# Down products of a tree layer and an expert layer with the inner units as the stationary operand, in an eight-core transformer stack

## Chip, cores and metric

The kernel runs on all 8 cores of one Trainium2 chip. Each core takes 4 of the 32 sequences (128 tokens of 128 channels each) through the whole stack by itself; the cores exchange nothing. The metric is the device time of the slowest core in microseconds (us).

## Reference

Eight layers follow each other, each as `x = x + layer(layernorm(x))`: attention over a context of 77 keys with 16 heads (twice), a tree layer after the first and an expert layer after the second, slot attention, a gated layer, attention without heads, and a mixing layer. The change touches the two of these that have a product from inner units back to the 128 channels:

```python
# tree layer: 8 trees of 255 nodes
logits = x @ W_in.T + b_in                       # W_in 2040 x 128
decisions = logits > 0
acts = silu(logits)
dmap = ...                                       # 1 on the path from the root that the decisions choose
out = (acts * dmap) @ W_out.T                    # W_out 128 x 2040

# expert layer: 16 experts of 64 units, 4 chosen per token, and a shared one of 128 units
hid = relu(x @ W1.T) ** 2
out = sum over experts of cw * (hid @ W2.T)  +  relu(x @ Ws1.T) ** 2 @ Ws2.T
```

## The kernel before

Everything is float32 except small masks in bfloat16. The 4 sequences of a core are two pairs `g` = 0 and 1, of 256 tokens each; every layer is pipelined over the two pairs, and layers overlap at their borders. Each engine's instructions stand in an order written out by hand: a layer is a `Phase` with one function per engine (`tensor`, `scalar`, `vector`, `gpsimd`), and engines meet by semaphores alone. The layers are numbered `p` = 0 to 7: the tree layer is 1, the second attention (`x1`) 2, the expert layer 3, slot attention 4.

The stream `x` has tokens on partitions and so is added to and normalised per token. Before a layer, TensorE transposes the normalised stream (`turn`, L277) and ScalarE copies the result to `xnT` (`take_turned`, L284), which has channels on partitions. The end of a layer in the two FFNs is:

- down products (L1135 in the tree layer, L1492 in the expert layer): the stationary operand is a chunk of the down weights, 128 units x 128 channels; the moving operand is the same chunk of units for 256 tokens. The sum over chunks gathers in one PSUM bank per pair, with channels on partitions;
- `take_out` (L290): ScalarE copies the sum to `outT`;
- `turn_back` (L296): TensorE transposes it, one 128x128 piece per sequence;
- `add` (L303): VectorE adds the result to `x` and takes the statistics of the next norm. GpSimd makes the reciprocal deviation from them (`power`, L255 and L260), and VectorE normalises (L268).

A float32 matmul shows in the trace as two records, each with a weight load of its own; a transpose is one record. `L230` (`keep_clock`) are matmuls on zeros with no use for the result, put where TensorE would idle.

Tree layer. A pair has 16 chunks (8 trees x 2), so there are 32 chunks `k`, and 16 steps of two chunks. In step `s` TensorE does the logits of chunks 2s+2 and 2s+3 (L1116), the two counts of step s (L1126, bfloat16: which nodes lie on the chosen path), and the down products of step s-1 (L1135). VectorE takes the decisions of the next step (L1221) and the two masks of this one (L1232); ScalarE the silu (L1187). `count` waits for the masks of the step before, since both use the same banks. Extra work stands at fixed steps: on TensorE `turn_back(0)` at step 9, the transposes of the next layer's input at 12, its query product (L670) at 13; on VectorE `add(0)` at 9, the next normalisation at 11, its part of taking the queries (`take_q_by_vector`, L782) at 14. After step 15 come the attention's first score products (L684) and its softmax on VectorE (L706 on).

Expert layer. A pair has 9 chunks (the shared expert first, then 8 of two experts each): up products (L1462), relu (L1552) and square (L1564) on ScalarE, spread routing weights by a product with a mask (L1481, bfloat16, 48 rows), their multiplication on VectorE (`weigh`, L1619), and the down products (L1492). At its end TensorE transposes the next layer's first pair (L277) and the context of slot attention (L1692), then `turn_back(1)`, and slot attention begins with three `keep_clock`, the context's keys (L1699), four `keep_clock`, its values (L1705), two `keep_clock`, the transposes of pair 1 (L277), a wait for the values' copy on ScalarE (L1722), ten `keep_clock`, and the first query product (L1826).

Of the kernel before, what the change touches and what calls it, by code (L numbers as in the profile page):

```python
# [627 lines left out]
class HeadsAttention(Phase):  # L628
# [177 lines left out]
    def tensor(self, pe):  # L806
# [24 lines left out]
        def sum_values(i, g):  # L831
            j, half = divmod(i, 2)
            if half == 0 and g == 0:
                if j == 0:
                    pe.wait_ge(self.context.v_ready, self.context.v_parts)
                else:
                    pe.wait_ge(self.buf.sums_taken, (SEQS - 1) * self.run + j)
# [234 lines left out]
class TreeFFN(Phase):  # L1072
# [31 lines left out]
    def tensor(self, pe):  # L1104
# [26 lines left out]
        def product(step):  # L1131
            for k in (2 * step, 2 * step + 1):
                g, t, c, m = self.chunk(k)
                pe.wait_ge(self.masked_ready, k + 1)
                nc.tensor.matmul(bank[:, self.OUT[g], cols(0)], w_out[0:m, t, c, :],  # L1135
                                 self.masked[0:m, k % self.BUFFERS, cols(g)],
                                 start=(k % self.PER == 0), stop=((k + 1) % self.PER == 0))\
                    .then_inc(self.product_done, 1)
# [8 lines left out]
        for step in range(self.CHUNKS // 2):  # L1147
# [15 lines left out]
            elif step == 9:  # L1163
                chip.turn_back(pe, self.back, 0, BESIDE)
            elif step == 12:
                chip.turn(pe, self.p + 1, 0, BESIDE)
            elif step == 13:
                self.after.project_q(pe, 0)
# [3 lines left out]
        chip.turn_back(pe, self.back, 1, BESIDE)  # L1172

    def scalar(self, act):
# [16 lines left out]
        def take_out(g):  # L1191
            act.wait_ge(self.product_done, self.PER * (g + 1))
            chip.take_out(act, g, bank[:, self.OUT[g], cols(0)])

        chip.w["tree_in"].wait(act)
        for k in range(self.CHUNKS):
# [5 lines left out]
            elif k == 18:  # L1202
                take_out(0)
            elif k == 27:
                chip.take_turned(act, self.p + 1, 0, BESIDE)
            elif k == 29:
                self.after.take_q_by_act(act, 0)
        chip.load_table(self.next_table)
        self.after.aside.square(act)
        take_out(1)  # L1210

    def vector(self, dve):
# [25 lines left out]
        def add(g):  # L1238
            dve.wait_ge(chip.out_turned, nth(self.back, g))
            chip.add(dve, self.p, g, by_seq(bank[:, BESIDE, cols(0)]))  # L1240
# [4 lines left out]
        for step in range(self.CHUNKS // 2):  # L1245
# [8 lines left out]
            elif step == 9:  # L1254
                add(0)
            elif step == 11:
                chip.normalise(dve, self.p + 1, 0)
            elif step == 14:
# [24 lines left out]
class MoeFFN(Phase):  # L1283
# [170 lines left out]
    def tensor(self, pe):  # L1454
# [31 lines left out]
        def product(g, n):  # L1486
            if n == 0:
                pe.wait_ge(self.squared, self.SQUARES * g + 1)
            elif n % 2:
                pe.wait_ge(self.hidden_ready, self.DOUBLES * g + n // 2 + 1)  # L1490
            k = self.order[n]
            nc.tensor.matmul(bank[:, self.OUT[g], cols(0)], w["w_down"][:, k, :],  # L1492
                             self.units[:, k, cols(g)], start=(n == 0), stop=(n == self.C - 1))\
                .then_inc(self.product_done, 1)
# [39 lines left out]
        pe.wait_ge(self.relu_ready, 2 * self.C)  # L1534
        chip.turn_back(pe, self.back, 0, self.BACK[0])
# [8 lines left out]
        chip.turn_back(pe, self.back, 1, self.BACK[1])  # L1544

    def scalar(self, act):
# [24 lines left out]

        def take_out(g):
# [1296 lines left out]
```

## Time and profile before

| | us |
|---|---|
| median of 3 runs (207.32 to 233.25) | 207.42 |
| the profiled execution itself | 207.11 |
| its span from the first to the last instruction, slowest core | 205.3 |
| spans of the 8 cores | 205.0 to 205.3 |
| granted TensorE clock, mean of each core | 0.997 to 1.000 |

The profiled execution is one run; what lies between its time and its span (1.8 us) is start and end of the program. Matmuls are pipelined and their ends are modelled, so the time that a matmul really takes from its neighbours is read from start to start, or from the chain of waits, which does that reckoning; the mean duration of a record is longer.

### The profile page before, as it was taken

Reading aid. Unit: us, or ns where it says so; the run is one execution under the profiler, and the core shown is the slowest. Engines: PE = TensorE matmul, PEld = TensorE weight load, DVE = VectorE, ACT = ScalarE, POOL = GpSimd, SP = SyncE. Lnnn points to the kernel's source line nnn. Section 1 sums busy time; section 2 is a strip of 40 time slices with the busy share of each in tenths; the row PEclk is TensorE's granted clock in tenths of the full one; section 3 lists DMA queues with packets and bytes.
Section 4 is the critical chain, followed back from the end, with each engine's and each line's share of the span. In section 5 each row is a group of like instructions: output and inputs, shape, how many; then the busy total and the mean of one; then the engine's idle time right before and its main releaser. Section 6 shows DMA issues by size and latency. Waiting matters only on the chain.

```text
span 205.3 us, 3573 instructions; the slowest of 8 cores (205.0 to 205.3 us)
## 1 busy us (share of the span) xinstructions
PE 190.6 (93%) x1164; PEld 151.2 (74%) x1164; DVE 139.8 (68%) x481; ACT 107.4 (52%) x288; POOL 52.2 (25%) x102
## 2 busy tenths in 40 slices
PE   7789998999999978999989999999999998999993
PEld 5568888778888767878866656967878677467773
DVE  2596667596788799887588684357656685786723
ACT  2566657744445845557567513566655641361341
POOL 8354451010010033742010011202203017273120
PEclk9999999999999999999999999999999999999999
DMA  5951995000000000000000000000000000000001
GB/s 104 288 160 33 283 324 186 8 0 0 0 3 0 2 0 3 2 2 0 3 0 2 0 0 3 0 0 0 3 0 2 2 3 0 0 0 3 2 0 51
DMA packets 4546, 7.55 MB, mean 37 GB/s; under 512 B 1763, under 2 KB 3555, under 8 KB 4144
## 3 DMA queue, kind: packets, MB, share of 16 engines
q1 hardware_dynamic: 4528, 7.33, 12.2%
q8 instruction: 9, 0.15, 0.3%
q14 instruction: 9, 0.07, 0.1%
HBM read 6.71 MB, written 0.26 MB: 34 GB/s over the span
## 4 chain that ended last, share of the span: by engine, by line
PE 65%; DVE 20%; ACT 5%; issue 4%; POOL 4%; POOLq 0%; DVEq 0%; ACTq 0%
PE bank L1116 7%; PE bank L1135 6%; PE bank L684 6%; PE bank L851 5%; PE bank L1492 4%; PE bank L821 3%; ACT slots_powers L1963 3%; PE bank L1462 2%; PE bank L2211 2%; PE bank L230 2%; PE bank L277 2%; PE bank L1126 2%; DVE xn L268 2%; PE bank L1826 2%; DVE head_below L706 2%
## 5 line engine op out<-in xcount | busy, mean ns | idle before, releaser
L230 PE MATMUL bank<-idle 128*128 128x256 bf16 x181 | 24.4, 284 | 1.0 <-POOL rms_eps L377 1.0
L255 POOL TENSOR_TENSOR ln_shifted_var<-ln_mean_var,ln_eps 128x2 f32<-128x2 f32 x16 | 3.2, 202 | 72.8 <-DVE ln_mean_var L249 71.4
L230 PEld LDWEIGHTS bank<-idle 128*128 128x128 bf16 x181 | 18.3, 102 | 4.6 <-POOL rms_eps L377 1.0
L1187 ACT ACTIVATE wide<-bank,w_tree_in 128x256 f32<-128x256 f32 (+1 forms) x32 | 13.5, 470 | 13.3 <-DVE tree_decide L1221 13.3
L684 PE MATMUL bank<-x_own_kT,head_qT 128*128 128x308 f32 x64 | 19.4, 427 | 0.9 <-DVE head_below L729 0.6
L951 ACT COPY head_powersT<-bank 128x384 f32<-128x384 f32 (+1 forms) x32 | 13.5, 433 | 12.5 <-PE bank L821 10.1
L851 PE MATMUL bank<-x_placed_v,head_powersT 128*128 128x36 f32 (+1 forms) x140 | 18.2, 269 | 0.0
L851 PEld LDWEIGHTS bank<-x_placed_v,head_powersT 128*128 128x128 f32 (+1 forms) x140 | 17.7, 191 | 0.4
L1116 PE MATMUL bank<-xnT,w_tree_in 128*128 128x256 f32 (+1 forms) x64 | 17.1, 384 | 0.0
L1135 PE MATMUL bank<-wide,w_tree_out 128*128 128x256 f32 (+1 forms) x64 | 16.5, 379 | 0.0
L1232 DVE SCALAR_TENSOR_TENSOR wide<-bank,w_tree_in,wide 128x256 f32<-128x256 f32 (+1 forms) x32 | 14.1, 479 | 1.3 <-PE bank L1126 0.6
L821 PE MATMUL bank<-w_first,head_powers 128*128 128x128 f32 (+1 forms) x70 | 12.3, 280 | 2.0 <-issue 1.1
L684 PEld LDWEIGHTS bank<-x_own_kT,head_qT 128*128 128x128 f32 x64 | 11.1, 190 | 4.0 <-issue 1.3
L268 DVE TENSOR_SCALAR xn<-x_stream,ln_mean_var,ln_rstd 128x128 f32<-128x128 f32 x32 | 9.5, 340 | 5.2 <-POOL ln_rstd L260 5.2
L1116 PEld LDWEIGHTS bank<-xnT,w_tree_in 128*128 128x128 f32 (+1 forms) x64 | 11.4, 189 | 2.3 <-ACT wide L1187 1.0
L1135 PEld LDWEIGHTS bank<-wide,w_tree_out 128*128 128x128 f32 (+1 forms) x64 | 10.9, 190 | 1.0
L821 PEld LDWEIGHTS bank<-w_first,head_powers 128*128 128x128 f32 (+1 forms) x70 | 8.4, 147 | 4.4 <-ACT head_powers L940 1.5
L1221 DVE TENSOR_SCALAR tree_decide<-bank,w_tree_in 128x256 bf16<-128x256 f32 x16 | 7.7, 479 | 5.8 <-PE bank L1116 5.8
L260 POOL TENSOR_TENSOR ln_rstd<-ln_shifted_var,minus_half 128x2 f32<-128x2 f32 x16 | 11.2, 697 | 1.3
L940 ACT ACTIVATE head_powers<-head_below 128x616 f32<-128x616 f32 x14 | 10.1, 721 | 1.7 <-DVE head_below L722 1.0
L1492 PE MATMUL bank<-wide,w_moe 128*128 128x256 f32 x36 | 9.8, 394 | 0.3 <-DVE wide L1619 0.3
L725 DVE TENSOR_REDUCE head_largest<-bank 128x8 f32<-128x616 f32 x8 | 6.4, 798 | 5.2 <-PE bank L684 5.2
(275 smaller groups left out, 423.9 us busy)
## 6 DMA issues: line engine op xcount, KB each, us to landing
w_moe<-in_moe SPq DMA_DIRECT2D x1, 1184.0 KB, 11.5
w_tree_in<-in_tree_in SPq DMA_DIRECT2D x1, 1029.0 KB, 9.5
w_tree_out<-in_tree_out SPq DMA_DIRECT2D x1, 1024.0 KB, 6.2
w_gated<-in_gated SPq DMA_DIRECT2D x1, 584.0 KB, 12.4
w_slots<-in_slots SPq DMA_DIRECT2D x1, 580.0 KB, 7.2
w_masks<-in_masks SPq DMA_DIRECT2D x1, 335.8 KB, 9.9
w_x<-in_x SPq DMA_DIRECT2D x1, 323.5 KB, 6.5
x_stream<-in_x SPq DMA_DIRECT2D x2, 128.0 KB, 4.0
```

The source lines that it names most:

```text
L230: self.nc.tensor.matmul(self.bank[:, bank, cols(0)], self.idle[:, :], self.idle[:, 0:1].broadcast_to([128, PAIR * TOK]), start=True, stop= ...
L260: self.nc.gpsimd.tensor_tensor(out=self.rstd[:, seqs(g)], in0=self.shifted[:, seqs(g)], in1=self.minus_half[:, seqs(g)], op=ALU.pow).then_ ...
L268: last = self.nc.vector.tensor_scalar(self.xn[:, j, :], self.x[:, j, :], self.mean_var[:, j, 0:1], self.rstd[:, j:j + 1], ALU.subtract, AL ...
L684: last = chip.nc.tensor.matmul(chip.bank[:, self.SCORES + quad, 0:QUAD * KEYS], buf.qT[:, quad, seq(j)], self.context.own_kT[:, j, :, :] . ...
L821: last = nc.tensor.transpose(bank[0:m, self.TURNED + g, at * TOK:(at + 1) * TOK], powers[:, 128 * c:128 * c + m], chip.ident[:, :])
L851: last = nc.tensor.matmul(bank[:, self.SUMS, to:to + self.WIDTH].rearrange("p (h d) -> p h d", d=HEAD_DIM + 1), buf.powersT[0:m, part, at ...
L951: nc.scalar.copy(buf.powersT[:, q % QUADS, 0:size], bank[:, self.TURNED + g, 0:size])\
L1116: nc.tensor.matmul(bank[0:m, self.IN + k % self.IN_BANKS, cols(0)], w_in[:, at:at + m], chip.xnT[:, cols(g)], start=True, stop=True)\
L1135: nc.tensor.matmul(bank[:, self.OUT[g], cols(0)], w_out[0:m, t, c, :], self.masked[0:m, k % self.BUFFERS, cols(g)], start=(k % self.PER == ...
L1187: nc.scalar.activation(self.act_of[0:m, k % self.BUFFERS, cols(g)], bank[0:m, self.IN + k % self.IN_BANKS, cols(0)], ACT.Silu, bias=b_in[0 ...
L1232: nc.vector.scalar_tensor_tensor(out=self.masked[0:m, k % self.BUFFERS, cols(g)], in0=bank[0:m, self.COUNT + c, cols(0)], scalar=target[0: ...
L1492: nc.tensor.matmul(bank[:, self.OUT[g], cols(0)], w["w_down"][:, k, :], self.units[:, k, cols(g)], start=(n == 0), stop=(n == self.C - 1))\
```

## The change

The down products swap their operands. The stationary operand is now a chunk of units for one sequence (128 units x 128 tokens), the moving one the down weights (128 columns). A chunk takes two matmuls, one for each sequence of the pair, in place of one. The sum comes with tokens on partitions, so `add` reads it from the bank of the products: all four `take_out` and `turn_back` of the two layers go. `add` waits for the last product. The second attention's first value product waits for the tree layer's last `add`, as it writes the bank that this reads. In the tree layer the extra work moves one step ahead: `add(0)` from step 9 to 8, the normalisation from 11 to 10, the transposes from 12 to 11, the query product from 13 to 12 and what takes the queries from 14 to 13. In the expert layer `add(0)` stands ahead of the pair's weighings in place of between them, and TensorE's wait for the last relu ahead of `turn_back(0)` goes.

```diff
@@ HeadsAttention.tensor, sum_values
                     pe.wait_ge(self.context.v_ready, self.context.v_parts)
+                    if self.follows:
+                        pe.wait_ge(chip.updated, nth(self.p - 1, 1))
@@ TreeFFN.tensor
                 pe.wait_ge(self.masked_ready, k + 1)
-                nc.tensor.matmul(bank[:, self.OUT[g], cols(0)], w_out[0:m, t, c, :],
-                                 self.masked[0:m, k % self.BUFFERS, cols(g)],
-                                 start=(k % self.PER == 0), stop=((k + 1) % self.PER == 0))\
-                    .then_inc(self.product_done, 1)
+                for a, j in enumerate(range(SEQS)[seqs(g)]):
+                    last = nc.tensor.matmul(bank[:, self.OUT[g], seq(a)],
+                                            self.masked[0:m, k % self.BUFFERS, seq(j)],
+                                            w_out[0:m, t, c, :],
+                                            start=(k % self.PER == 0 and a == 0),
+                                            stop=((k + 1) % self.PER == 0 and a == PAIR - 1))
+                last.then_inc(self.product_done, 1)
...
-            elif step == 9:
-                chip.turn_back(pe, self.back, 0, BESIDE)
+            elif step == 11:
+                chip.turn(pe, self.p + 1, 0, BESIDE)
             elif step == 12:
-                chip.turn(pe, self.p + 1, 0, BESIDE)
-            elif step == 13:
                 self.after.project_q(pe, 0)
...
         self.after.scores(pe, 1)
-        chip.turn_back(pe, self.back, 1, BESIDE)
@@ TreeFFN.vector
         def add(g):
-            dve.wait_ge(chip.out_turned, nth(self.back, g))
-            chip.add(dve, self.p, g, by_seq(bank[:, BESIDE, cols(0)]))
+            dve.wait_ge(self.product_done, self.PER * (g + 1))
+            chip.add(dve, self.p, g, by_seq(bank[:, self.OUT[g], cols(0)]))
...
-            elif step == 9:
+            elif step == 8:
                 add(0)
-            elif step == 11:
+            elif step == 10:
                 chip.normalise(dve, self.p + 1, 0)
-            elif step == 14:
+            elif step == 13:
                 self.after.take_q_by_vector(dve, 0)
@@ MoeFFN.tensor
-            nc.tensor.matmul(bank[:, self.OUT[g], cols(0)], w["w_down"][:, k, :],
-                             self.units[:, k, cols(g)], start=(n == 0), stop=(n == self.C - 1))\
-                .then_inc(self.product_done, 1)
+            for a, j in enumerate(range(SEQS)[seqs(g)]):
+                last = nc.tensor.matmul(bank[:, self.OUT[g], seq(a)], self.units[:, k, seq(j)],
+                                        w["w_down"][:, k, :], start=(n == 0 and a == 0),
+                                        stop=(n == self.C - 1 and a == PAIR - 1))
+            last.then_inc(self.product_done, 1)
...
-        pe.wait_ge(self.relu_ready, 2 * self.C)
-        chip.turn_back(pe, self.back, 0, self.BACK[0])
         products(1, 0)
...
         self.after.context.turn_unit(pe)
-        chip.turn_back(pe, self.back, 1, self.BACK[1])
@@ MoeFFN.vector
         self.share_out(dve, step, 1)
+        add(0)
         weigh(1, 0)
         weigh(1, 1)
-        add(0)
         weigh(1, 2)
```

The two `take_out` of each layer on ScalarE go as well, and the mixing layer, the one that keeps them, counts its own from 0 in place of 2. Lines of the changed kernel are two higher than before from the attention's value products on (L1118, L1128 and L1138 for L1116, L1126 and L1135), and 5 lower, later 12, from the expert layer on.

TensorE in the tree layer, steps 9 and the start of 10, before (`wide` are the masked units, `outT` the copied sum):

```order
L1116 MATMUL bank<-xnT,w_tree_in 128x256
L1116 MATMUL bank<-xnT,w_tree_in 127x256
L1126 MATMUL bank<-tree_decide,w_masks 128x256
L1126 MATMUL bank<-tree_decide,w_masks 127x256
L1135 MATMUL bank<-wide,w_tree_out 128x256 x2
L296 MATMUL bank<-w_first,outT 128x128 x2
```

The same place in the changed kernel:

```order
L1118 MATMUL bank<-xnT,w_tree_in 128x256
L1118 MATMUL bank<-xnT,w_tree_in 127x256
L1128 MATMUL bank<-tree_decide,w_masks 128x256
L1128 MATMUL bank<-tree_decide,w_masks 127x256
L1138 MATMUL bank<-w_tree_out,wide 128x128 x4
L1118 MATMUL bank<-xnT,w_tree_in 128x256
```

The two products of 256 columns became four of 128, and the two transposes behind them are gone.

VectorE over steps 14 and 15 of the tree layer, before (`tree_decide` are decisions, `wide` the masks, `head_qT` the taken queries):

```order
L1221 TENSOR_SCALAR tree_decide<-bank,w_tree_in 128x256 [waits tree_counted,tree_logits_ready]
L1232 SCALAR_TENSOR_TENSOR wide<-bank,w_tree_in,wide 128x256 [waits tree_product_done,tree_act_ready,tree_counted]
L1232 SCALAR_TENSOR_TENSOR wide<-bank,w_tree_in,wide 127x256 [waits tree_product_done,tree_act_ready,tree_counted]
L782 TENSOR_SCALAR head_qT<-bank,w_x 32x256 [waits head_q_made]
L782 TENSOR_SCALAR head_qT<-bank,w_x 32x256
```

The same place in the changed kernel, from the end of step 13 on:

```order
L782 TENSOR_SCALAR head_qT<-bank,w_x 32x256 [waits head_q_made]
L782 TENSOR_SCALAR head_qT<-bank,w_x 32x256
L1216 TENSOR_SCALAR tree_decide<-bank,w_tree_in 128x256 [waits tree_counted,tree_logits_ready]
L1227 SCALAR_TENSOR_TENSOR wide<-bank,w_tree_in,wide 128x256 [waits tree_product_done,tree_act_ready,tree_counted]
L1227 SCALAR_TENSOR_TENSOR wide<-bank,w_tree_in,wide 127x256 [waits tree_product_done,tree_act_ready,tree_counted]
```

The queries are now taken ahead of the last decisions and of the masks of step 14, in place of behind them.

TensorE from the last down products of the expert layer to the context's values, before (`slots_ctx_unit` is the normed context):

```order
L1492 MATMUL bank<-wide,w_moe 128x256 x4
L277 MATMUL bank<-w_first,xn 128x128 x2
L1692 MATMUL bank<-w_first,slots_ctx_unit 128x77 x4
L296 MATMUL bank<-w_first,outT 128x128 x2
L230 MATMUL bank<-idle 128x256 x3
L1699 MATMUL bank<-slots_ctx_unitT,w_slots 128x308
L230 MATMUL bank<-idle 128x256 x4
L1705 MATMUL bank<-w_slots,slots_ctx_unitT 77x128 x4
```

The same place in the changed kernel:

```order
L1488 MATMUL bank<-w_moe,wide 128x128 x8
L277 MATMUL bank<-w_first,xn 128x128 x2
L1680 MATMUL bank<-w_first,slots_ctx_unit 128x77 x4
L230 MATMUL bank<-idle 128x256 x3
L1687 MATMUL bank<-slots_ctx_unitT,w_slots 128x308
L230 MATMUL bank<-idle 128x256 x4
L1693 MATMUL bank<-w_slots,slots_ctx_unitT 77x128 x4
```

The transposes with their wait for ScalarE's copy are gone; all else keeps its place.

## Rows read from the trace of the kernel before

**Rows 1.** Part 1 of the page, busy time by engine, and the granted clock.

```profile
PE 190.6 (93%) x1164; PEld 151.2 (74%) x1164; DVE 139.8 (68%) x481; ACT 107.4 (52%) x288; POOL 52.2 (25%) x102
...
PEclk9999999999999999999999999999999999999999
```

**Rows 2.** Chain of waits in steps of the tree layer: start, length, what.

```profile
55.53 0.87 PE bank L1135 x4
56.40 0.86 PE bank L1116 x4
...
58.35 0.22 PE bank L296 x2
58.58 0.86 PE bank L1116 x4
...
60.53 0.95 PE bank L1116 x4
```

**Rows 3.** Part 5 of the page, the down products' groups.

```profile
L1135 PE MATMUL bank<-wide,w_tree_out 128*128 128x256 f32 (+1 forms) x64 | 16.5, 379 | 0.0
...
L1492 PE MATMUL bank<-wide,w_moe 128*128 128x256 f32 x36 | 9.8, 394 | 0.3 <-DVE wide L1619 0.3
```

**Rows 4.** Chain of waits in the mixing layer, matmuls of 128 columns.

```profile
199.39 0.22 PE bank L2601 x2
...
200.28 0.45 PE bank L2610 x4
200.73 0.22 PE bank L2601 x2
```

**Rows 5.** Line 2603: weight loads, ns at least, median and at most.

```profile
L2603 PEld LDWEIGHTS bank<-wide x8: 191/192/192, 199.3 to 201.2; 128*128 128x128 f32 x8
```

**Rows 6.** Chain of waits at the first attention's output product.

```profile
31.96 0.52 PE bank L763 x4
```

**Rows 7.** Timeline at the tree layer's add(0): start, length, engine, line, idle before.

```profile
58.61 0.42 DVE L303 TENSOR_TENSOR x_stream<-bank,x_stream 128x256 f32<-128x256 f32 x1 [0.32 <-PE bank L296]
```

**Rows 8.** Timeline of the tree layer's steps 13 to 15.

```profile
64.58 1.03 PE L1116 MATMUL bank<-xnT,w_tree_in 128*128 128x256 f32 x4
...
65.75 0.88 DVE L1232 SCALAR_TENSOR_TENSOR wide<-bank,w_tree_in,wide 128x256 f32<-128x256 f32 x2
...
66.96 1.02 PE L1116 MATMUL bank<-xnT,w_tree_in 128*128 128x256 f32 x4
...
67.59 0.48 DVE L1221 TENSOR_SCALAR tree_decide<-bank,w_tree_in 128x256 bf16<-128x256 f32 x1 [0.96 <-PE bank L1116]
...
68.14 0.95 DVE L1232 SCALAR_TENSOR_TENSOR wide<-bank,w_tree_in,wide 128x256 f32<-128x256 f32 x2
...
69.12 1.00 DVE L782 TENSOR_SCALAR head_qT<-bank,w_x 32x256 f32<-32x256 f32 x2
69.14 0.13 PEld L1126 LDWEIGHTS bank<-tree_decide,w_masks 127*127 127x127 bf16 x1 [0.31 <-DVE wide L1232]
...
69.30 1.03 PE L1135 MATMUL bank<-wide,w_tree_out 128*128 128x256 f32 x4
```

**Rows 9.** Timeline of the expert layer's end, pair 1.

```profile
118.30 1.28 DVE L1619 TENSOR_TENSOR wide<-wide,bank 128x512 f32<-128x512 f32 x2 [1.84 <-PE bank L1481]
...
123.89 0.37 ACT L290 COPY outT<-bank 128x256 f32<-128x256 f32 x1 [4.83 <-PE bank L1492]
...
124.80 0.42 DVE L303 TENSOR_TENSOR x_stream<-bank,x_stream 128x256 f32<-128x256 f32 x1 [1.61 <-PE bank L296]
...
126.21 1.10 PE L1705 MATMUL bank<-w_slots,slots_ctx_unitT 128*77 128x128 f32 x8
...
127.34 0.58 ACT L1722 COPY slots_v<-bank 77x512 f32<-77x512 f32 x1 [1.19 <-PE bank L1705]
...
127.77 0.44 PE L277 MATMUL bank<-w_first,xn 128*128 128x128 f32 x2 [0.24 <-DVE xn L268]
...
128.07 1.27 PE L230 MATMUL bank<-idle 128*128 128x256 bf16 x10
```

More of the change, by code:

```diff
@@ L1189, in silu @@
                                  bias=b_in[0:m, t, c:c + 1]).then_inc(self.act_ready, 1)
-        def take_out(g):
-            act.wait_ge(self.product_done, self.PER * (g + 1))
-            chip.take_out(act, g, bank[:, self.OUT[g], cols(0)])
         chip.w["tree_in"].wait(act)
@@ L1201, in scalar @@
                 chip.take_turned(act, self.p, 1, BESIDE)
-            elif k == 18:
-                take_out(0)
+            elif k == 25:
+                chip.take_turned(act, self.p + 1, 0, BESIDE)
             elif k == 27:
-                chip.take_turned(act, self.p + 1, 0, BESIDE)
-            elif k == 29:
                 self.after.take_q_by_act(act, 0)
@@ L1209, in scalar @@
         self.after.aside.square(act)
-        take_out(1)
     def vector(self, dve):
@@ L1570, in take_parts @@
                 .then_inc(self.partsT_ready, 1)
-        def take_out(g):
-            act.wait_ge(self.product_done, self.C * (g + 1))
-            chip.take_out(act, g, bank[:, self.OUT[g], cols(0)])
         for n in range(3):
@@ L1602, in scalar @@
         take_parts(1)
-        take_out(0)
         square(1, 2)
         square(1, 3)
-        take_out(1)
         self.after.take_turned(act, 0)
@@ L1624, in add @@
         def add(g):
-            dve.wait_ge(chip.out_turned, nth(self.back, g))
-            chip.add(dve, self.p, g, by_seq(bank[:, self.BACK[g], cols(0)]))
+            dve.wait_ge(self.product_done, self.C * (g + 1))
+            chip.add(dve, self.p, g, by_seq(bank[:, self.OUT[g], cols(0)]))
         step = Steps(dve, self.step_done)
@@ L2710, in build @@
         x3 = ContextAttention(chip, 6)
-        mix = MixFFN(chip, 7, 2)
+        mix = MixFFN(chip, 7, 0)
         moe = MoeFFN(chip, 3, 1)
```

## Prediction, made before the changed kernel was run

> **What bounds the kernel now.** I read the page's busy times first. TensorE is busy for 190.6 of 205.3 us and its clock is granted in full throughout [rows 1], so the change stands or falls with what it does to TensorE's stream. The chain of waits says where that stream is the end itself. In the tree layer the chain runs over TensorE alone: a step is 4 records of logits in 0.86 us, two counts in 0.22 and 4 records of down products in 0.87 [rows 2], 1.96 in all. VectorE has idle time in most steps there (0.96 us ahead of the decisions in [rows 8]). In the expert layer the chain is TensorE for pair 0's products, and for pair 1's a zigzag between TensorE and VectorE's weighings, which begins when VectorE has been idle for 1.84 us [rows 9]. So I take both layers stage by stage.
>
> **The products.** The reader is to look at start to start, not at mean durations (379 ns in [rows 3], which overlap). A record of 256 columns takes 0.87/4 = 0.217 us of the stream, a chunk's product (two records) 0.434. After the change it is four records of 128 columns, each with a float32 load of a full 128x128. The mixing layer runs just this form already, with its own activations as stationary side: eight records from 199.39 to 200.28 are 0.111 us each, the four of L2610 up to 200.73 are 0.1125 [rows 4]. Each has a load of 192 ns [rows 5], so loads overlap one another and the streams. A chunk becomes 4 x 0.1115 = 0.446: +0.012 us. Bounds for the unknown: no loss at all if a record of half the columns takes half the time (0.1085), and L763's four records in 0.52 us, 0.13 each [rows 6], which would be +0.086 a chunk; L763 waits for a ScalarE copy before its first record, so I stay with the nearest rows, 0.111 to 0.1125, which don't wait.
>
> How many chunks lie on the path? In the tree layer 30 of the 32 come before the first score product; the last two stand behind it, where VectorE's softmax ends last. In the expert layer pair 0's eight expert chunks lie in the stretch that TensorE sets, and of the last eight, six: each weighing waits for a spread that stands behind the products before it, while chunks 5 and 6 cover the last weighing. That is 14. Sum: 44 x 0.012 = +0.53 us, between 0 and +3.8.
>
> What a load of its own for every 128 columns costs is the price of this change, and [rows 4] have it in them. The Trainium skill, page "TensorE: Matmul & The Clock Gate", section "The mechanism" (of its part on packing), speaks against the change: a load overlaps a running matmul only where the two use different row groups. All loads here use all rows, so by that rule a chunk would pay for two more loads in the open, which rival C prices; the trace disagrees, as records of 0.111 us can't hold a load of 0.192 that overlaps nothing.
>
> **The transposes and copies.** turn_back(0) of the tree layer stands in TensorE's stream, between the products and the next logits, for 0.22 us [rows 2]: -0.22. turn_back(1) there runs in a gap of TensorE (after the scores it waits for VectorE and ScalarE), and VectorE reaches add(1) only after its softmax, when the transposes have long ended: 0. In the expert layer turn_back(0) falls into the wait for the first weighing of pair 1, before which VectorE is idle for 1.84 us [rows 9]: 0. The four copies on ScalarE are each 0.37 us on an engine that has idle time on both sides: 0 for themselves.
>
> The last turn_back(1) is the step that looks worth most. The copy starts at 123.89, right behind the last product; then come the transposes, and add(1) starts at 124.80 [rows 9]. Without them it would start at about 123.95 (the products of this stretch end 0.07 later, by six chunks of 0.012), and by the chain (statistics, GpSimd, normalisation) the transposes of pair 1, now at 127.77, could start at 126.9. But I ask what is late next. In TensorE's order the context's values L1705 stand before them, with start at 126.21 because of ScalarE's copy of the keys, and two keep_clock behind; eight records of about 0.117 and two of 0.107 us end at 127.36, and the transposes can't start before. Behind them TensorE waits for ScalarE's copy of the values, 127.34 + 0.58 = 127.92 [rows 9], and only then come the ten keep_clock, which ended last before the first query. They start at 128.07 now; with 0.05 from a copy's end to the next load it will be 128.00. The 0.85 us shrink to -0.07. The context's chain doesn't depend on turn_back: its own waits on ScalarE pace it. Below, the bound is -0.4 (the transposes' own shift, if the copy weren't in the way), above 0.
>
> **The moved steps of the tree layer.** add(0) at step 8 waits for the sixteenth product, which ends about 0.1 us after the masks, where it waited 0.32 for the transposes [rows 7]. It delays the next decisions as before, by which the logits two steps on took 0.95 in place of 0.86 on the chain [rows 2]; by the same reckoning this 0.09 stays within 0.03: 0. The normalisation, the transposes (0.22 in the stream as before) and the query product (0.43, as before) move without a wait of their own.
>
> What is left is the taking of the queries, 1.00 us of VectorE [rows 8]. Before, it stood behind the masks of step 14, and ahead of these the query product gave VectorE 0.43 us of slack: step 13's logits start at 64.58, step 14's at 66.96. In step 14 decisions ran at 67.59 (+0.63 from its logits), masks at 68.14 to 69.09, and the last count's load had to wait until 69.14, since it needs both masks; the products behind came at 69.30, 0.17 late [rows 8]. Now, with m the start of step 13's logits: masks end at m + 2.05 (65.75 + 0.88 - 64.58), the queries at m + 3.07. Step 14's logits start at m + 1.98 already, so the decisions, due at m + 2.61, run from 3.09 to 3.57, and the masks from 3.59 to 4.47. The last count's load can start at m + 4.52, which is 2.54 after step 14's logits; before it was 69.14 - 66.96 = 2.18. The products of step 14 and the scores behind them start 0.36 later, of which 0.02 is the longer product that this wait swallows: +0.34. Behind it waits the whole second attention, since its softmax starts when the first scores land. Bounds: 0, if VectorE catches up, and +0.5. The new wait for `updated` costs nothing: the add stands in front of VectorE's second softmax, whose scores TensorE has long made, and the first value product needs powers that ScalarE makes and copies only then.
>
> **Sum.** +0.53 - 0.22 + 0.34 - 0.07 = +0.58 us. Against the profiled execution's own 207.11 that is 207.69. That execution lies 0.31 below the median of 207.42, from which the sum gives 208.0. I predict 207.9.
>
> **Rivals.**
>
> A, the cheap steps don't cost: VectorE's catching up spares the 0.34, and the end of the expert layer gives back its 0.4. For it: the 1.61 us that VectorE waited for L296 [rows 9] is real, and VectorE has idle time in every step. Against it: the order in front of the transposes, worked out above. +0.53 - 0.22 - 0.4 = -0.1: 207.3, or 207.0 on the profiled execution. Still no change.
>
> B, slower: the 128-column records run at L763's pace of 0.13 us when the loads must wait for masks that VectorE has just written. The place is the load of each chunk's units, now behind a semaphore's data in place of fixed weights. 44 x 0.086 = +3.8 and the other terms +0.05: 211.3. It passes 2% (4.15 us, about what a measurement of this kernel can tell from no change) from 0.132 us a record on. Against it: masks are ready about 1 us ahead of their products, L2610 loads fresh activations too and holds 0.1125, and the old load carried the same wait.
>
> C, much slower: added loads are not covered. By the trace a load lasts 0.19 us [rows 5]; if each of the two more per chunk stood in the open, 88 x 0.19 = +16.7: 224. Against it stands [rows 4], where a load for every record costs next to nothing. This is what the rule of the Trainium skill quoted above would make of the change.
>
> **How the numbers follow.** Forecast 0.65; A 0.22; B 0.07, of which less than half passes 2%; C 0.02; something on the fast side that I don't see (two idle gaps closing in line) 0.04. Faster by over 2%: 0.02. Slower by over 2%: 0.04. Within: 0.94. The range takes A at its low end with the spread of the runs (206.7) and goes up to a pace of about 0.119 us a record, 44 x 0.03 = 1.3 more, rounded up: 209.3. Outside it are B, C and a little on each side, under 2 in 10.
>
> **What would show it.** Right: in the tree layer a step of 1.98 us where it was 1.96, four records in 0.446; no L296 before step 10; the last count of the layer waits about 0.5 us for VectorE; in the expert layer add(1) some 0.8 us earlier against the last product, but the ten keep_clock still start just behind the copy of the values. Wrong: records of 0.12 or more; no longer wait at step 15; or keep_clock starting well before 128 on this trace's scale, less the shift of what is ahead.

## Result and profile after

| | before | after |
|---|---|---|
| median, us (13 runs each) | 207.42 | 208.08 |
| lowest and highest | 207.18, 233.25 | 207.78, 233.13 |
| ratio, 95% interval | | 1.0031 (1.002 to 1.0041) |
| the profiled execution itself | 207.11 | 208.53 |
| spans of the 8 cores in it | 205.0 to 205.3 | 205.5 to 206.8 |

The changed kernel is 0.64 us slower (0.0031 x 207.42), far inside 2%. The forecast was 207.9 with a sum of +0.58. (The highest times are runs in which one die's clock fell; the ratio leaves them out.)

Part 1 of the page of after answers to [rows 1]:

```profile
PE 191.5 (93%) x1256; PEld 155.3 (75%) x1256; DVE 139.9 (68%) x481; ACT 106.1 (51%) x284; POOL 52.0 (25%) x102
...
PEclk9999999999999999999999999999999999999999
```

TensorE has 92 records more (100 more for the products, 8 transposes fewer) and 0.9 us more of busy time; ScalarE lost its four copies. The groups of the down products show why busy time is a poor guide here. Columns: busy us, mean ns | idle before.

```profile
L1138 PE MATMUL bank<-w_tree_out,wide 128*128 128x128 f32 (+1 forms) x128 | 16.9, 274 | 0.0
...
L1488 PE MATMUL bank<-w_moe,wide 128*128 128x128 f32 x72 | 10.0, 282 | 0.6 <-DVE wide L1607 0.6
```

A mean record fell only from 379 to 274 ns [rows 3] although it has half the columns, but these means overlap; what it takes from the stream stands in the chain of waits of after, in the tree layer (start, length, what):

```profile
57.48 0.87 PE bank L1118 x4
58.35 0.22 PE bank L1128 x2
58.57 0.89 PE bank L1138 x8
59.46 0.92 PE bank L1118 x4
...
68.95 0.22 PE bank L1128 x2
69.17 0.89 PE bank L1138 x8
70.06 0.02 issue
70.08 0.27 PE bank L1128
70.35 0.03 issue
70.38 0.32 PE bank L1128
70.70 0.89 PE bank L1138 x8
```

Eight records, two chunks, take 0.89 us, 0.111 each, and a step is 59.46 - 57.48 = 1.98 us, where before had 0.87 and 1.96 [rows 2]. Behind step 9's down products (58.57) no transposes stand. At the end of the layer two counts take 0.64 us with their waits (70.06 to 70.70). In a step without a wait they take 0.22, and the same two took 0.39 before:

```profile
68.21 0.87 PE bank L1135 x4
69.07 0.39 PE bank L1126 x2
69.46 0.87 PE bank L1135 x4
```

So 0.25 us of the 0.64 is new.

**Where to measure.** The profiled execution is 1.4 us longer than before's, twice what the ratio says. Its chain on the slowest core has, near its start, a wait that before's doesn't have:

```profile
2.19 6.86 DMA w_rest<-in_rest
```

This is a landing of weights ahead of the first attention. No other core's chain shows it. Cores 0, 2 and 7 wait for another landing (`ctxT`, 5.25 to 5.34 us); with core 3 they start the tree layer at 37.4 to 37.9 us, the other four at 36.6 to 36.8, where all of before's start at 36.6 to 37.0. So the layers are compared on a stretch that leaves the start out: from the first logits of the tree layer to the last down product of the mixing layer, start to start. The lines' own views give its ends (after on core 5, the two numbers behind the durations are first and last start):

```profile
L1118 PE MATMUL bank<-xnT,w_tree_in x64: 377/379/483, 36.6 to 67.3; 128*128 128x256 f32 x32, 128*127 128x256 f32 x32
```

```profile
L2598 PE MATMUL bank<-w_mix,wide x8: 275/275/275, 200.3 to 202.0; 128*128 128x128 f32 x8
```

202.0 - 36.6 = 165.4. All eight cores give 165.3 or 165.4; all eight of before give 164.8. Here are the same readings of every kernel of this study, medians over the cores, cut at the start of the last record of the tree's down products, of the first and the last record of the expert layer's, and of slot attention's first query product:

| kernel | tree layer | to expert products | expert products | to first query | rest | stretch |
|---|---|---|---|---|---|---|
| before | 34.9 | 32.7 | 18.9 | 5.7 | 72.6 | 164.8 |
| after | 35.4 | 32.6 | 19.2 | 5.5 | 72.7 | 165.35 |
| tq14 | 35.1 | 32.6 | 19.2 | 5.55 | 72.6 | 165.05 |
| split | 35.3 | 32.6 | 19.2 | 5.6 | 72.65 | 165.3 |
| late_v_before | 34.8 | 32.7 | 18.9 | 5.7 | 72.6 | 164.75 |
| late_v_after | 35.3 | 32.6 | 19.2 | 5.1 | 72.6 | 164.8 |
| tree_only | 35.3 | 32.6 | 18.9 | 5.7 | 72.6 | 165.1 |
| moe_only | 34.85 | 32.7 | 19.2 | 5.6 | 72.6 | 164.95 |
| moe_only_again | 34.85 | 32.7 | 19.2 | 5.6 | 72.6 | 164.9 |
| moe_late_v | 34.9 | 32.7 | 19.2 | 5.1 | 72.6 | 164.5 |
| two_turns | 35.6 | 32.6 | 19.2 | 5.6 | 72.6 | 165.6 |
| moe_late_v_five | 34.8 | 32.7 | 19.2 | 4.5 | 72.8 | 164.0 |
| after_again | 35.3 | 32.6 | 19.2 | 5.5 | 72.7 | 165.3 |

A reading has steps of 0.1 us, so the pieces don't add up to the last digit. To a hundredth the same starts give a stretch of 164.79 us before, 165.33 after, 165.03 in tq14, 165.32 in split, 164.83 in late_v_after, 165.18 in tree_only, 164.95 in moe_only, 164.46 in moe_late_v and 165.54 in two_turns.

The pieces need care at two cuts. A cut at the start of the last down record leaves that record to the next piece, and it takes 0.22 us of the stream before and 0.11 after. So 0.1 us of what the tree layer and the expert products seem to lose (0.5 and 0.3 in the table) only moved across the cut, and the pieces behind them seem to give it back. Without that the change costs 0.4 in the tree layer and 0.2 in the expert products, and gives back 0.06 at the end of the expert layer: +0.54 us.

The timeline of after around the moved taking of the queries answers to [rows 8]:

```profile
67.12 0.88 DVE L1227 SCALAR_TENSOR_TENSOR wide<-bank,w_tree_in,wide 128x256 f32<-128x256 f32 x2
...
67.92 1.03 PE L1118 MATMUL bank<-xnT,w_tree_in 128*128 128x256 f32 x4
68.03 1.00 DVE L782 TENSOR_SCALAR head_qT<-bank,w_x 32x256 f32<-32x256 f32 x2
...
69.06 0.48 DVE L1216 TENSOR_SCALAR tree_decide<-bank,w_tree_in 128x256 bf16<-128x256 f32 x1
69.46 1.81 DVE L1227 SCALAR_TENSOR_TENSOR wide<-bank,w_tree_in,wide 128x256 f32<-128x256 f32 x4
...
70.38 0.13 PEld L1128 LDWEIGHTS bank<-tree_decide,w_masks 127*127 127x127 bf16 x1 [0.23 <-DVE wide L1227]
```

The queries (L782) now stand ahead of the decisions of the last step, which start at 69.06, 1.14 us after step 14's logits, where it was 0.63. The second count's load waits for both masks until 70.38, 2.46 after those logits; before it was 2.18.

And the timeline of after at the end of the expert layer answers to [rows 9]:

```profile
125.16 0.38 PE L277 MATMUL bank<-w_first,xn 128*128 128x128 f32 x2
...
125.36 0.42 DVE L303 TENSOR_TENSOR x_stream<-bank,x_stream 128x256 f32<-128x256 f32 x1 [0.73 <-PE bank L1488]
...
127.61 1.10 PE L1693 MATMUL bank<-w_slots,slots_ctx_unitT 128*77 128x128 f32 x8
127.68 0.60 DVE L268 TENSOR_SCALAR xn<-x_stream,ln_mean_var,ln_rstd 128x128 f32<-128x128 f32 x2 [1.08 <-POOL ln_rstd L260]
...
128.75 0.58 ACT L1710 COPY slots_v<-bank 77x512 f32<-77x512 f32 x1 [1.19 <-PE bank L1693]
...
128.77 0.38 PE L277 MATMUL bank<-w_first,xn 128*128 128x128 f32 x2
...
129.47 1.27 PE L230 MATMUL bank<-idle 128*128 128x256 bf16 x10 [0.32 <-ACT slots_v L1710]
```

The add starts right behind the products and the normalised pair 1 is there at 128.28 (127.68 + 0.60), but its transposes stand behind the values and two `keep_clock` in TensorE's order and start at 128.77; the ten `keep_clock` start 0.14 us behind the copy of the values (128.75 + 0.58 = 129.33). Before they started 0.15 behind it, too [rows 9], and the chain of waits of before came there by the add and the transposes:

```profile
127.77 0.44 PE bank L277 x2
128.21 1.13 PE bank L230 x10
```

Two chains ended together there, and of these only that of the add got clearly shorter.

### The profile page after: what moved, and what is told of

It is laid out like the page before. It is cut to its first block, busy times and chain, and to the rows that moved or that the text cites. A ratio compares the mean times of both kernels' runs of the same rounds, so it can differ in the third digit from the quotient of the medians.

```text
span 206.8 us, 3753 instructions; the slowest of 8 cores (205.5 to 206.8 us)
## 1 busy us (share of the span) xinstructions
PE 191.5 (93%) x1256; PEld 155.3 (75%) x1256; DVE 139.9 (68%) x481; ACT 106.1 (51%) x284; POOL 52.0 (25%) x102
## 4 chain that ended last, share of the span: by engine, by line
PE 64%; DVE 18%; ACT 6%; issue 4%; DMA 3%; POOL 1%; SPq 1%; POOLq 0%; DVEq 0%; ACTq 0%
PE bank L1118 7%; PE bank L1138 6%; PE bank L684 6%; PE bank L853 5%; PE bank L1488 4%; DMA w_rest<-in_rest 3%; PE bank L821 3%; ACT slots_powers L1951 3%; PE bank L1457 2%; PE bank L2199 2%; PE bank L230 2%; PE bank L1128 2%; PE bank L1814 2%; DVE head_below L706 2%; PE bank L277 2%
## 5 line engine op out<-in xcount | busy, mean ns | idle before, releaser
L230 PE MATMUL bank<-idle 128*128 128x256 bf16 x181 | 25.4, 291 | 1.3 <-POOL rms_eps L377 1.0
L1118 PE MATMUL bank<-xnT,w_tree_in 128*128 128x256 f32 (+1 forms) x64 | 17.1, 385 | 0.0
L1138 PE MATMUL bank<-w_tree_out,wide 128*128 128x128 f32 (+1 forms) x128 | 16.9, 274 | 0.0
L1138 PEld LDWEIGHTS bank<-w_tree_out,wide 128*128 128x128 f32 (+1 forms) x128 | 15.6, 191 | 0.1
L1118 PEld LDWEIGHTS bank<-xnT,w_tree_in 128*128 128x128 f32 (+1 forms) x64 | 10.7, 189 | 1.7 <-ACT wide L1189 1.0
L1488 PE MATMUL bank<-w_moe,wide 128*128 128x128 f32 x72 | 10.0, 282 | 0.6 <-DVE wide L1607 0.6
L1488 PEld LDWEIGHTS bank<-w_moe,wide 128*128 128x128 f32 x72 | 9.1, 191 | 1.7 <-DVE wide L1607 0.9
```

What stands on the lines that cost most here:

```text
L230: self.nc.tensor.matmul(self.bank[:, bank, cols(0)], self.idle[:, :], self.idle[:, 0:1].broadcast_to([128, PAIR * TOK]), start=True, stop= ...
L1118: nc.tensor.matmul(bank[0:m, self.IN + k % self.IN_BANKS, cols(0)], w_in[:, at:at + m], chip.xnT[:, cols(g)], start=True, stop=True)\
L1138: last = nc.tensor.matmul(bank[:, self.OUT[g], seq(a)], self.masked[0:m, k % self.BUFFERS, seq(j)], w_out[0:m, t, c, :], start=(k % self.P ...
L1488: last = nc.tensor.matmul(bank[:, self.OUT[g], seq(a)], self.units[:, k, seq(j)], w["w_down"][:, k, :], start=(n == 0 and a == 0), stop=(n ...
```

## Experiments

Eleven runs of nine kernels besides the changed one, which is run again as the last; each in five rounds beside the kernel before. tq14, split and the two late_v kernels ran on one chip, tree_only, moe_only, moe_late_v and two_turns on a second, moe_only_again and moe_late_v_five on a third, after_again on a fourth. The ratio of each is to the kernel before on its own chip (medians 207.18 to 207.27 us).

**1. tq14: the queries at their old step.** In after, `take_q_by_vector` goes back behind the masks of step 14.

```diff
-            elif step == 13:
+            elif step == 14:
                 self.after.take_q_by_vector(dve, 0)
```

> The changed kernel with VectorE's taking of the queries put back to step 14 of the tree layer, all else as changed. Measure: the stretch from the first logits of the tree layer to the last product of the mixing layer, 164.8 us before and 165.35 changed on all cores. Theory (the moved taking makes the last count wait for VectorE, worth 0.26 us): the second load of the last L1128 comes about 2.2 us after step 14's logits in place of 2.46, the stretch shrinks by 0.2 to 0.3, ratio to before about 1.002. Rival (the step doesn't matter, the loss is all in the products): stretch unchanged within 0.05, ratio 1.003.

Measured: 207.58 us, ratio 1.0019 (1.0008 to 1.0031), stretch 165.05, which is 0.3 less than after. The chain of tq14 at the layer's end:

```profile
68.40 0.89 PE bank L1138 x8
69.30 0.36 PE bank L1128 x2
69.66 0.89 PE bank L1138 x8
```

From one pair of products to the next it is 1.26 us, in after 1.53. So this one step of order costs 0.27 to 0.3 us, half of the whole loss.

**2. split: the number of records alone.** In before the products keep the weights as stationary side, but go as two matmuls of 128 columns; transposes and copies stay.

```diff
-                nc.tensor.matmul(bank[:, self.OUT[g], cols(0)], w_out[0:m, t, c, :],
-                                 self.masked[0:m, k % self.BUFFERS, cols(g)], ...)
+                for a, j in enumerate(range(SEQS)[seqs(g)]):
+                    last = nc.tensor.matmul(bank[:, self.OUT[g], seq(a)], w_out[0:m, t, c, :],
+                                            self.masked[0:m, k % self.BUFFERS, seq(j)], ...)
```

> The kernel before, with each down product of both layers as two matmuls of 128 columns, one per sequence, but the down weights still the stationary side; copies and transposes stay. Theory (44 chunks on the path at 4 records of 0.1115 in place of 2 of 0.217, whatever lies in the load): a step's products take 0.89 us on the chain, the stretch grows by about 0.5 us, ratio 1.0025. Rival (the load of freshly written units costs something of its own): the split alone costs clearly less, records of 0.109, stretch +0.1 or less.

Measured: 207.68 us, ratio 1.0017 (1.0006 to 1.0028), stretch 165.3, +0.53 to a hundredth. Its chain:

```profile
51.56 0.89 PE bank L1136 x8
52.45 0.87 PE bank L1116 x4
```

The 0.89 us of after, with fixed weights on the stationary side. So the price of the products is that of twice as many records with twice as many loads; that the loaded data is fresh from VectorE adds nothing that can be read. Records and loads were doubled together, so the run doesn't say which of the two costs the 0.02.

**3. late_v_before and late_v_after: the wait for the values at its first use.** The same edit in either kernel: TensorE's wait for the copy of slot attention's values moves from ahead of the ten `keep_clock` to the first product that reads the values.

```diff
         pe.wait_ge(ctx.consts, 2)
-        pe.wait_ge(ctx.v_ready, 1)
         chip.keep_clock(pe, 10, 5)
...
+            if it == 0 and u == 0:
+                pe.wait_ge(ctx.v_ready, 1)
             pe.wait_ge(self.shares_ready, nth(it, u))
```

> The kernel before, with TensorE's wait for the copy of the context's values moved from in front of the ten keep_clock to in front of the first use of the values. Theory: here the transposes of pair 1 (L277) end last anyway or nearly so, so the ten keep_clock start at most 0.1 us earlier after them; stretch -0.05 to -0.1, no measurable change. Rival (this wait sets the start of slot attention already before the change by its whole length): -0.3 or more.

Measured: 207.19 us, ratio 0.9999 (0.9988 to 1.0009), stretch 164.75.

> The same edit in the changed kernel. Theory (the removed transposes did bring the last add 0.9 us forward, but TensorE's order and this wait ate it): the ten keep_clock start about 0.4 us earlier, right behind L277; the stretch shrinks by 0.35 to 0.45, several times more than with the same edit in the kernel before. Rival (the chain through add(1) and the normalisation is still what ends last, and there was no gain to free): under 0.1, as in the kernel before.

Measured: 207.29 us, ratio 0.9999 (0.999 to 1.0008), stretch 164.83, 0.5 less than after and somewhat more than the 0.35 to 0.45 expected. Its timeline:

```profile
124.49 0.38 PE L277 MATMUL bank<-w_first,xn 128*128 128x128 f32 x2
...
127.99 0.26 PEld L277 LDWEIGHTS bank<-w_first,xn 128*128 128x128 f32 x2
128.08 0.58 ACT L1710 COPY slots_v<-bank 77x512 f32<-77x512 f32 x1 [1.19 <-PE bank L1693]
128.10 0.38 PE L277 MATMUL bank<-w_first,xn 128*128 128x128 f32 x2
128.21 1.09 PEld L230 LDWEIGHTS bank<-idle 128*128 128x128 bf16 x10
128.32 1.27 PE L230 MATMUL bank<-idle 128*128 128x256 bf16 x10
```

The ten now start 0.22 us after the transposes and 0.34 before the copy ends. From the transposes of pair 0 (124.49) to the ten it is 3.83 us, where after had 4.31 (129.47 - 125.16), before 4.37 and late_v_before 4.35. The two runs tell why the earlier add was worth nothing: with the wait where it was, it ends at the copy; moving the wait alone gains nothing either, since before's transposes end there as well. Both together give 0.5 us, a little more than the 0.4 that the prediction's rival A had wanted from the add alone.

**4. tree_only and moe_only: one layer at a time.** Each takes the changed class of one layer and leaves the other as before.

> Only the tree layer is changed (its products, its transposes and copies gone, its steps moved); the expert layer is as before. Theory (all of the price of the tree layer stays on the path and nothing comes back later): by the terms 30 x 0.012 = +0.36, transposes -0.22, moved taking of the queries +0.26 to +0.34, so +0.4 to +0.48; the stretch from the first logits of the tree layer to the last product of the mixing layer becomes 165.1 to 165.3 us where before has 164.8, a ratio of about 1.002. Rival (the two layers share one loss, which sits in the expert layer): stretch 164.8 to 164.9, ratio 1.000.

Measured: 207.6 us, ratio 1.0019 (1.001 to 1.0028), stretch 165.1.

> Only the expert layer is changed; the tree layer is as before. Theory: pair 0 +0.10, products of pair 1 +0.08, end of the layer -0.07: stretch 164.85 to 165.0 where before has 164.8, a ratio of 1.0003 to 1.001; the ten matmuls that keep the clock still start about 0.15 us behind the copy of the values. Rival (add(1), which comes 0.9 us earlier, is worth something by itself): stretch 164.5 or less, ratio under 0.999.

Measured: 207.84 us, ratio 1.0025 (1.0015 to 1.0035), stretch 164.95. The stretches hold: to a hundredth +0.39 and +0.16, together the 0.54 of the whole change within 0.01. The ratio of moe_only does not: 0.5 us, above what its stretch allows.

**5. moe_only_again.** The same kernel on another chip.

> The kernel with only the expert layer changed, once more: its stretch in the trace was 0.15 us longer than before's, its measured ratio 1.0025, which is 0.5 us. Theory (the stretch is the effect, the rest is scatter of the times ahead of and behind it): stretch 164.9 to 165.0 again, ratio 1.000 to 1.0015. Rival (the change of this layer costs something outside the stretch that one profiled execution doesn't show): ratio 1.002 or more again.

Measured: 208.0 us, ratio 1.0038 (1.0025 to 1.0051), stretch 164.9. The rival holds. The spans of its cores show where the extra time isn't. Means over the runs that the ratios rest on, us:

| | slowest core's span | run's time less that span |
|---|---|---|
| before (27 runs, beside moe_only) | 205.46 | 1.79 |
| moe_only (9) | 205.61 | 2.18 |
| moe_only_again (5) | 205.58 | 2.33 |
| moe_late_v (11) | 205.13 | 1.82 |
| tree_only (11) | 205.82 | 1.83 |

Against before on their own chips (205.42 on that of moe_only_again) the spans are 0.15 and 0.16 longer, as the stretch says. The other 0.4 to 0.5 us lie outside the slowest core's span, and moe_late_v, which differs by one wait, doesn't have them. So they don't show as work of the layer; what they are stays open, since the profile doesn't show that time.

**6. moe_late_v: the expert layer changed, the wait moved.** The edit of 3 in moe_only.

> Only the expert layer is changed, and TensorE's wait for the copy of the values stands at its first use, behind the queries, not ahead of the ten matmuls that keep the clock. Theory: the end of the expert layer gives back 0.4 to 0.5 us once that wait is out of the way, which outweighs the +0.1 to +0.15 of its products: stretch 164.35 to 164.55 where before has 164.8, a ratio of about 0.998 to 0.999, and the fastest kernel so far. Rival (the wait moved gives that only together with the changed tree layer): stretch as before, ratio 1.000.

Measured: 206.97 us, ratio 0.9982 (0.9973 to 0.9991), stretch 164.5: faster than both kernels, by 0.3 to 0.4 us against before. The interval lies under 1 as a whole, but far inside 2%.

**7. two_turns: two more transposes in the tree loop.** In after, the transposes of step 11 are issued twice.

```diff
             elif step == 11:
+                pe.wait_ge(chip.xn_ready, nth(self.p + 1, 0))
+                for j in range(PAIR):
+                    nc.tensor.transpose(bank[:, BESIDE, seq(j)], chip.xn[:, j, :], chip.ident[:, :])
                 chip.turn(pe, self.p + 1, 0, BESIDE)
```

> The changed kernel, with the two float32 transposes of step 11 of the tree layer issued twice into the same bank (the first pair's result is written over). It puts back into TensorE's stream what the change took out of it once. Theory: two transposes in the loop cost 0.22 us: the stretch goes from 165.35 to 165.55 or 165.6, the ratio to the kernel before from 1.003 to about 1.004. Rival (they hide in slack of the steps, so that the change gained nothing by taking them out, and the products or the taking of the queries cost less than reckoned): stretch 165.3 to 165.4, as the changed kernel.

Measured: 207.97 us, ratio 1.0053 (1.002 to 1.0085, from six runs of which one took 210.0 us), stretch 165.6. The chain:

```profile
61.73 0.89 PE bank L1138 x8
62.62 0.22 PE bank L1171 x2
62.84 0.22 PE bank L277 x2
63.06 0.86 PE bank L1118 x4
```

The extra pair (L1171) takes 0.22 us, and the stretch is 0.21 longer to a hundredth: the loop has no slack in which two transposes hide, so the pair that the change took out gained its 0.22.

**8. moe_late_v_five: five `keep_clock` in place of ten.** In moe_late_v, ahead of the first queries.

```diff
-        chip.keep_clock(pe, 10, 5)
+        chip.keep_clock(pe, 5, 5)
```

> Only the expert layer changed and the wait for the values at its first use, as in the fastest kernel so far, with five matmuls that keep the clock ahead of the first queries in place of ten. Theory (with the wait out of the way these ten are what stands between the transposes of pair 1 and the queries, 0.11 us each): stretch 164.0 to 164.2 where the same kernel with ten has 164.5, ratio to before about 0.996. Rival 1 (the copies and squares of pair 1 on ScalarE end last instead): stretch 164.3 to 164.5. Rival 2 (the granted clock falls in the slot layer): stretch 165 or more and a mean clock under 0.99.

Measured: 206.42 us, ratio 0.9959 (0.9946 to 0.9972), stretch 164.0. Of the five taken away (0.55 us) 0.5 came through. The cores' view shows the granted clock held on seven cores:

```profile
core 0: 204.2 us, clock 1.000
core 1: 207.1 us, clock 0.991
```

Core 1 started its tree layer 2.9 us late in this execution; its stretch is 163.9 like the others', and its granted clock is 0.91 over the first 20 us and 1.00 from 120 to 160, where slot attention stands. So the second rival, a falling clock there, did not come. This is the fastest version of the study, 0.8 us under before, which is still inside 2%.

**9. after_again.** The changed kernel once more, on another chip.

> The changed kernel once more. Its first measurement had cores' spans of 205.98 us (median), which is 0.85 above before's, while its stretch from the tree layer's first logits to the mixing layer's last product is only 0.55 longer: 0.3 us lies ahead of the stretch, where some cores waited longer for a transfer of weights. Theory (that wait belongs to the occasion, not to the kernel): stretch 165.3 to 165.4 again, median span 205.6 to 205.7, ratio 1.002 to 1.003. Rival (it belongs to this program): median span 205.9 or more, first logits of some cores at 37.3 us or later, ratio 1.003 or more.

Measured: 207.69 us against 207.18, ratio 1.0033 (1.0022 to 1.0045), stretch 165.3, median span 205.6, first logits at 36.7 to 36.9 us on all cores. The late start of the first trace belonged to that occasion. The ratio lies a hair above what was expected, at what the rival had named, with its interval across both; the rival's two other signs did not come. The ratio goes by the slowest core of each run: its span is 206.04 in the mean, against 205.39 of before, +0.65, where the median core has +0.5.

## Why the prediction was right, and where it was not

By its own terms, against the two profiled executions:

| term | predicted | measured | by |
|---|---|---|---|
| products, 44 chunks | +0.53 | +0.53 | split's stretch, 165.32 - 164.79; 0.89 us for two chunks |
| transposes in the loop | -0.22 | -0.22 | two_turns: the pair is 0.22, the stretch moves by 0.21 |
| moved taking of the queries | +0.34 | +0.26 to +0.3 | 2.46 against 2.18, less the 0.02 that the prediction takes off; tq14 |
| end of the expert layer | -0.07 | -0.06 | from the transposes of pair 0 to the ten `keep_clock`, 4.37 to 4.31 |
| sum | +0.58 | +0.54 | stretch; ratio +0.64 |

**The products** were priced from the mixing layer's rows [rows 4], the nearest that didn't wait, and not from L763 [rows 6]. That was the choice that decided, and it held: 0.111 us a record, in 32 chunks of the tree layer and in the expert layer. Where in the kernel they bind was right, too: in split, with the 0.1 us at each cut taken out, 0.3 in the tree layer and 0.2 in the expert products are longer, where 30 and 14 chunks of 0.012 make 0.36 and 0.17. split shows that the price hangs on the number of records with their loads and not on what is loaded, which the rows could not tell. With that rival B falls.

**Rival C** falls as well: the loads of after last 187 to 192 ns each and come every 111 ns, beside matmuls that use all rows as well.

```profile
L1138 PEld LDWEIGHTS bank<-w_tree_out,wide x128: 187/191/192, 42.0 to 73.1; 128*128 128x128 f32 x64, 127*128 127x128 f32 x64
```

The Trainium skill (page "TensorE: Matmul & The Clock Gate", section "The mechanism") says that a load overlaps a running matmul only in other row groups; the same section also lets a load go ahead of running matmuls into a background weight buffer. The first rule alone doesn't describe this kernel: with the duration of the loads in the trace it would have made it 16.7 us longer, where the products cost 0.5. The trace is in line with the second.

**The taking of the queries** was mis-sized, by 0.04 to 0.08. The second count's load came at +2.46 after step 14's logits and not +2.54. The step of the prediction that failed is the last piece of its string of VectorE's starts. With m the start of step 13's logits (65.94), the queries came at m + 2.09 (reckoned 2.07) and the decisions at m + 3.12 (reckoned 3.09); but the masks came at m + 3.52 and not 3.59, 0.40 behind the start of the decisions. The reckoning added the decisions' whole listed duration, 0.48, and a gap, as instructions stand that wait for TensorE between; here nothing was waited for, and VectorE's instructions follow each other closer than their durations (two masks in a row start 0.40 us apart in [rows 8], 0.88 less the 0.48 of one). The sign named for the last counts, a wait of about 0.5 us, came as 0.42 (0.64 against 0.22). The mechanism, an engine that comes late and hands its lateness to the last count, is what tq14 shows.

**The end of the expert layer** came out in size, and that the copy of the values bounds it is shown by the pair of experiments 3. But that -0.07 and -0.06 agree is luck. The prediction had the ten start 0.05 us behind the copy in place of 0.15, and held that the context's chain doesn't change; the distance is 0.14, and it is the context's chain that is 0.06 shorter, from the transposes of pair 0 to the values 2.45 us (127.61 - 125.16) in place of 2.51 (126.21 - 123.70). These are before's transposes, and the first copy behind them on ScalarE that both kernels have, before and then after:

```profile
123.70 0.38 PE L277 MATMUL bank<-w_first,xn 128*128 128x128 f32 x2
124.16 0.38 ACT L1930 COPY slots_h<-bank 128x256 f32<-128x256 f32 x1
```

```profile
125.58 0.37 ACT L1918 COPY slots_h<-bank 128x256 f32<-128x256 f32 x1 [5.40 <-PE bank L277]
```

It starts 0.42 us behind the transposes after and 0.46 before, where `take_out` (123.89, 0.37 us [rows 9]) stands right ahead of it. So the copies that the prediction put at 0 for themselves are most likely where the 0.06 comes from; split, which keeps them, still has 4.37. No run takes the copy out alone.

**Rival A** falls: nothing spared the queries' price. But the 0.4 that it wanted from the add is real, even 0.5, and one wait away.

The forecast of 207.9 lies between two bases, 207.69 for the profiled execution and 208.0 for the median. The median came to 208.08, but the profiled execution to 208.53, as its slowest core started the tree layer at 37.9 us where before's did at 37.0.

What the prediction had not weighed is that the program's time holds parts which no core's span shows. For moe_only they are nearly as large as the whole effect.

Not tried: the changed tree layer with the queries at step 14 and the moved wait together; tq14 and late_v_after suggest, as an estimate, a stretch of 165.33 - 0.3 - 0.5 = 164.53, no better than moe_late_v.

## What to carry to other kernels

Swapping a product's operands to save a transpose is a trade in TensorE records: here twice the records of half the columns cost 2 to 3% more stream time (0.89 against 0.87 us for two chunks), a transpose saved 0.11, and so the swap pays where enough of the saved transposes and copies stand on the path. Here one pair of transposes out of four did, 0.22 us against 0.53 of the products. When a long chain is cut, look for the second chain that ends in the same place: here 0.9 us of an earlier add came to nothing until a wait behind it was moved to its first use, and then gave 0.5. And a step moved ahead of a loaded engine's work costs on that engine, whatever it frees elsewhere: 0.3 us, more than the transposes had given.

## What was not expected of the hardware

- Weight loads of 187 to 192 ns sustain a rate of one every 111 ns in a row of eight; neither the engine that wrote the data nor its being weights or activations changes it (after and split: 0.89 us for eight).
- The listed durations of VectorE's instructions in a row without waits overlap: the masks started 0.40 us behind the start of decisions that are listed with 0.48, and two masks take 0.88 us together [rows 8].
- A kernel can have 0.4 to 0.5 us between the slowest core's span and the run's time that its neighbour with one wait moved doesn't have (means of 2.18 and 2.33 on two chips, against 1.79 to 1.83 of the others). The cause is open.
